# An eight-expert block on eight cores: earlier row transposes, final norms taken from expert 5's state, and a last product in parts

### Which function is being tuned?

```python
def _L0_ffn_ref(x, choice_w, w1, w2):
    E = choice_w.shape[0]                      # 8
    k = S * N_EXPERT_CAPACITY // E             # 512 rows for each expert
    probs = jax.nn.softmax(jnp.einsum('bsd,ed->bse', x, choice_w), axis=-1)
    G, I = jax.lax.top_k(jnp.swapaxes(probs, -1, -2), k)
    x_in = jnp.take_along_axis(x[:, None, :, :], I[..., None], axis=2)
    h = jax.nn.silu(jnp.einsum('bekd,edf->bekf', x_in, w1))
    x_mlp = jnp.einsum('bekf,efd->bekd', h, w2)
    out = jnp.zeros_like(x).at[b_idx, I].add(G[..., None] * x_mlp)
    return out

x = _layernorm(x + _L0_attn_ref(x, ...), axis=-1)
x = _layernorm(x + _L0_ffn_ref(x, choice_w, w1, w2), axis=-1)
```

### What does the change do?

The transposes of expert e+1 move one row tile ahead (from expert 1 on): the first stands ahead of the four row tiles, the others behind tiles 0 to 2. The sixteen tiles of `accd` are loaded once experts 0 to 5 are in it, normed in ScalarE's stream during experts 6 and 7 and stored plainly, eight at a time in eight buffers. Expert 6's rows are gathered, added, normed into `n6` (the space of two `w1` buffers), written back unnormed for expert 7, and their normed form is put over the plain rows once all plain stores have landed; expert 7's rows are put over these. The last row tile of expert 7 is computed in column parts of 512, 256 and 256, and expert 7's rows are normed by VectorE (GpSimd gives the power). The last two `w2` loads move from the SP queue to GpSimd's. The row indices that left out expert 7 (`dve_rest`, `pool_put`) go.

```diff
@@ -210 +210 @@
     ysc = ar.alloc("ysc", 4 * D, M4, F32)
     g.d["ysc"] = cols(ysc, D, 4)
     own = ar.alloc("fin", 8 * D, M4, F32)
-    lent = [g.d[n][i].bitcast(F32)[:, D * j:D * (j + 1)] for n in ("w1r", "w2r") for i in (2, 3) for j in range(2)]
-    g.d["fin"] = cols(own, D, 8) + lent
+    g.d["fin"] = cols(own, D, 8)
+    g.d["n6"] = [g.d["w1r"][i].bitcast(F32)[:, D * j:D * (j + 1)] for i in (2, 3) for j in range(2)]
     g.d["ste"] = [own[:, 0:4 * D], own[:, 4 * D:8 * D], ysc]
     for n, shp, dt in (
...
@@ -1358 +1346 @@
     return g.PS[k % 6]
-def pe_last(g, T, pss):
-    for nh in range(2):
+def pe_last(g, T):
+    e, tm = E - 1, 3
+    T.wait_ge(g.a_gx.sem, g.a_gx.at(e, 3))
+    for k, (lo, hi) in enumerate(LAST_PARTS):
         for kk in range(16):
-            w2 = g.w2r[(4 * (E - 1) + kk // 4) % 6].rearrange("p (kk q) -> p kk q", kk=4)
-            mm = T.matmul(pss[nh][:, 0:512], g.h_fm[kk][:, 384:512], w2[:, kk % 4, 512 * nh:512 * (nh + 1)],
+            w2 = g.w2r[(4 * e + kk // 4) % 6].rearrange("p (kk q) -> p kk q", kk=4)
+            mm = T.matmul(last_bank(g, tm, k)[:, 0:hi - lo], g.h_fm[kk][:, 384:512], w2[:, kk % 4, lo:hi],
                           start=(kk == 0), stop=(kk == 15))
-        mm.then_inc(g.pe_f2.sem, g.pe_f2.up(E - 1, 3) if nh == 1 else g.pe_f2.up(E - 1, 3, "half"))
+        mm.then_inc(g.pe_f2.sem, g.pe_f2.up(e, tm, k))
 def pe_moe(g, T):
...
@@ -1395 +1385 @@
                     pe_list(g, T, 1 + t // 16, t % 16)
             elif e + 2 < E:
                 pe_list(g, T, e + 2, m)
+        if 0 < e < E - 1:
+            pe_gx(g, T, e + 1, 0)
         for tm in range(4):
             pss = [pe_bank(g, T, 24 * e + 16 + 2 * tm + nh) for nh in range(2)]
             if (e, tm) == (E - 1, 3):
-                pe_last(g, T, pss)
+                pe_last(g, T)
                 continue
             for kk in range(16):
                 Q = 4 * e + kk // 4
...
@@ -1408 +1400 @@
                         s = g.a_e0 if Q < 2 else g.p_e0
                         T.wait_ge(s.sem, s.at(4 + Q))
                     elif kk % 4 == 0:
-                        T.wait_ge(g.d_w2[Q % 6].sem, g.d_w2[Q % 6].at(Q))
+                        T.wait_ge(w2_sig(g, Q).sem, w2_sig(g, Q).at(Q))
                 w2 = g.w2r[Q % 6].rearrange("p (kk q) -> p kk q", kk=4)
                 for nh in range(2):
                     mm = T.matmul(pss[nh][:, 0:512], g.h_fm[kk][:, 128 * tm:128 * (tm + 1)],
                                   w2[:, kk % 4, 512 * nh:512 * (nh + 1)], start=(kk == 0), stop=(kk == 15))
             mm.then_inc(g.pe_f2.sem, g.pe_f2.up(e, tm))
-            if e + 1 < E:
+            if e == 0:
                 pe_gx(g, T, e + 1, tm)
+            elif e + 1 < E and tm < 3:
+                pe_gx(g, T, e + 1, tm + 1)
 def dve_moe(g, V):
...
@@ -1431 +1425 @@
             for t in range(NT):
                 dve_onehot(g, V, e + 2, t)
             dve_list(g, V, e + 2)
-        if e == 0:
-            dve_rest(g, V)
+        if e == E - 2:
+            for t in range(4):
+                dve_fin(g, V, t)
+        if e == E - 1:
+            for t in range(8, NT):
+                dve_fin(g, V, t)
         for tm in range(4):
-            if e == E - 1 and tm == 0:
-                for t in range(NT):
-                    V.wait_ge(g.d_fl[t // 2].sem, g.d_fl[t // 2].at(t | 1))
-                    dve_norm(g, V, "out", t, g.fin[t], g.fnc[:, 2 * t:2 * t + 2])
             if e == E - 1:
                 dve_last(g, V, tm)
                 continue
...
@@ -1447 +1441 @@
                     V.wait_ge(g.d_gy.sem, g.d_gy.at(e, 3))
                 for nh in range(2):
                     dve_add(g, V, e, tm, nh)
+                V.wait_ge(g.v_f2.sem, g.v_f2.at(e, 2 * tm + 1))
+                dve_row(g, V, NT + tm, g.ysc[tm])
+                if tm == 0:
+                    for t in range(4, 8):
+                        dve_fin(g, V, t)
                 continue
             if e > 0:
                 V.wait_ge(g.d_sc[tm].sem, g.d_sc[tm].at(e - 1))
...
@@ -1457 +1456 @@
                                 op0=ALU.mult).then_inc(g.v_f2.sem, g.v_f2.up(e, 2 * tm + nh))
+def out_stats(g, V, t, src, parts):
+    i = OUT_ORDER.index(t)
+    st = g.lnst[i % 4]
+    if i >= 4:
+        V.wait_ge(g.v_mv.sem, g.v_mv.at("out", OUT_ORDER[i - 4]))
+    for k, (lo, hi) in enumerate(parts):
+        op = V.bn_stats(out=st[:, 6 * k:6 * (k + 1)], in_=src[:, lo:hi])
+    return st, op
+def out_mean(g, V, t, st, op):
+    op.then_inc(g.v_bn.sem, g.v_bn.up("out", t))
+    V.wait_ge(g.v_bn.sem, g.v_bn.at("out", t))
+    V.bn_aggr(out=g.fnc[:, 2 * t:2 * t + 2], in_=st).then_inc(g.v_mv.sem, g.v_mv.up("out", t))
+def dve_row(g, V, t, src):
+    st, op = out_stats(g, V, t, src, ((0, 512), (512, 1024)))
+    out_mean(g, V, t, st[:, 0:12], op)
+def dve_fin(g, V, t):
+    V.wait_ge(g.d_fl[t % 8].sem, g.d_fl[t % 8].at("in", t))
+    dve_row(g, V, t, g.fin[t % 8])
 def dve_add(g, V, e, tm, nh):
     y = g.ysc[tm][:, 512 * nh:512 * (nh + 1)]
     V.scalar_tensor_tensor(out=y, in0=g.PS[(24 * e + 16 + 2 * tm + nh) % 6][:, 0:512],
...
@@ -1464 +1490 @@
                            op1=ALU.add).then_inc(g.v_f2.sem, g.v_f2.up(e, 2 * tm + nh))
+LAST_PARTS = ((0, 512), (512, 768), (768, 1024))
+def last_bank(g, tm, k):
+    return g.PS[6] if k == 2 else g.PS[(24 * (E - 1) + 16 + 2 * tm + k) % 6]
 def dve_last(g, V, tm):
-    e = E - 1
+    e, t, y = E - 1, NT + 4 + tm, g.ysc[tm]
     if tm == 0:
         V.wait_ge(g.d_gy.sem, g.d_gy.at(e, 3))
-    st = g.lnst[tm]
-    V.wait_ge(g.v_mv.sem, g.v_mv.at("out", NT - 4 + tm))
-    for nh in range(2):
-        V.wait_ge(g.pe_f2.sem, g.pe_f2.at(e, tm, "half") if (tm, nh) == (3, 0) else g.pe_f2.at(e, tm))
-        dve_add(g, V, e, tm, nh)
-        V.wait_ge(g.v_f2.sem, g.v_f2.at(e, 2 * tm + nh))
-        op = V.bn_stats(out=st[:, 6 * nh:6 * (nh + 1)], in_=g.ysc[tm][:, 512 * nh:512 * (nh + 1)])
-    op.then_inc(g.v_bn.sem, g.v_bn.up("out", NT + tm))
-    V.wait_ge(g.v_bn.sem, g.v_bn.at("out", NT + tm))
-    V.bn_aggr(out=g.fnc[:, 2 * (NT + tm):2 * (NT + tm) + 2], in_=st[:, 0:12]).then_inc(g.v_mv.sem, g.v_mv.up("out", NT + tm))
+    i = OUT_ORDER.index(t)
+    V.wait_ge(g.v_mv.sem, g.v_mv.at("out", OUT_ORDER[i - 4]))
+    st = g.lnst[i % 4]
+    parts = LAST_PARTS if tm == 3 else ((0, 512), (512, 1024))
+    for k, (lo, hi) in enumerate(parts):
+        V.wait_ge(g.pe_f2.sem, g.pe_f2.at(e, tm, k) if tm == 3 else g.pe_f2.at(e, tm))
+        V.scalar_tensor_tensor(out=y[:, lo:hi], in0=last_bank(g, tm, k)[:, 0:hi - lo],
+                               scalar=g.gcol[:, 4 * e + tm:4 * e + tm + 1], in1=y[:, lo:hi], op0=ALU.mult,
+                               op1=ALU.add).then_inc(g.v_f2.sem, g.v_f2.up(e, 2 * tm + k))
+        V.wait_ge(g.v_f2.sem, g.v_f2.at(e, 2 * tm + k))
+        op = V.bn_stats(out=st[:, 6 * k:6 * (k + 1)], in_=y[:, lo:hi])
+    out_mean(g, V, t, st[:, 0:6 * len(parts)], op)
+    V.wait_ge(g.v_mv.sem, g.v_mv.at("out", t))
+    V.tensor_scalar(out=g.fnc[:, 48 + t:49 + t], in0=g.fnc[:, 2 * t + 1:2 * t + 2], scalar1=EPS_LN, scalar2=None,
+                    op0=ALU.add).then_inc(g.v_ve.sem, g.v_ve.up(tm))
+    V.wait_ge(g.p_ln.sem, g.p_ln.at("out", t))
+    V.tensor_scalar(out=y, in0=y, scalar1=g.fnc[:, 2 * t:2 * t + 1], scalar2=g.fnc[:, 96 + t:97 + t],
+                    op0=ALU.subtract, op1=ALU.mult).then_inc(g.v_ap.sem, g.v_ap.up(tm))
 def act_gx(g, A, e, c):
...
@@ -1523 +1565 @@
                 A.wait_ge(g.pe_f2.sem, g.pe_f2.at(e - 1, 3))
             A.activation(out=g.h_fm[m], in_=g.PS[(24 * e + m) % 6][:, 0:512],
                          func=AF.Silu).then_inc(g.a_f1.sem, g.a_f1.up(e, m))
-            if e == E - 1 and m in (9, 11, 13, 15):
-                act_fin(g, A, m // 2 - 4)
+            if e == E - 1 and m in FIN_AFTER:
+                act_fin(g, A, FIN_AFTER[m])
         for i in range(4):
             if e + 1 < E:
                 act_gx(g, A, e + 1, i)
+            if e == E - 2 and i in (1, 2):
+                for t in range(4 * (i - 1), 4 * i):
+                    act_fin(g, A, t)
+        if e == E - 2:
+            for t in range(NT, NT + 3):
+                act_fin(g, A, t)
 def pool_gather(g, P, e):
...
@@ -1561 +1609 @@
             if tm == 0 and e > 0:
                 for j in range(4):
                     P.wait_ge(g.d_sc[j].sem, g.d_sc[j].at(e - 1))
-            put = dict(out=g.accd[:, :], out_offset=IndirectOffsetOnAxis(g.idxc[:, 4 * e + tm:4 * e + tm + 1], 0),
-                       in_=g.ysc[tm], in_offset=None)
-            if e < ADDED:
-                P.indirect_dma_start(compute_op=ALU.add, **put).then_inc(g.d_sc[tm].sem, g.d_sc[tm].up(e))
-            else:
-                P.indirect_dma_start(**put).then_inc(g.d_sc[tm].sem, g.d_sc[tm].up(e))
-        if e + 2 < E:
-            pool_gather(g, P, e + 2)
-        if ADDED <= e + 1 < E - 1:
-            pool_rows(g, P, e + 1)
+            P.indirect_dma_start(out=g.accd[:, :],
```

(142 more changed lines are left out.)

### Where does the old version spend its time?

How to read it: one execution, slowest core, us unless ns; L and a number is a source line. 1 busy time by engine, 2 the same in 40 slices (tenths; PEclk the granted TensorE clock), 3 DMA queues, 4 the chain that set the end, 5 groups by cost and what they waited for, 6 DMA issues and landing times.

```text
span 1126.6 us, 20991 instructions; the slowest of 8 cores (1103.9 to 1126.6 us)
## 1 busy us (share of the span) xinstructions
PE 976.1 (87%) x6351; PEld 524.2 (47%) x6471; DVE 503.8 (45%) x1186; ACT 529.0 (47%) x877; POOL 314.7 (28%) x419
## 2 busy tenths in 40 slices
PE   3988979899989999989702899999999999999981
PEld 1455545556555656545402344444444444444430
DVE  3456656667666667776657222120202020202362
ACT  2566657666656766778844312222221212131351
POOL 1123334444544432222101232031303021231134
PEclk9999999999999999999955899999999999999996
DMA  9986988976887775336785999999898989893894
GB/s 249 170 158 138 158 179 168 180 178 151 155 183 168 156 160 138 123 124 235 250 291 216 276 163 208 218 213 213 172 227 159 231 153 240 145 296 94 291 347 163
DMA packets 48602, 217.95 MB, mean 193 GB/s; under 512 B 6133, under 2 KB 6133, under 8 KB 39152
## 3 DMA queue, kind: packets, MB, share of 16 engines
q0 software_dynamic: 23728, 101.46, 50.8%
q1 hardware_dynamic: 24768, 115.15, 29.5%
HBM read 219.50 MB, written 67.11 MB: 254 GB/s over the span
## 4 chain that ended last, share of the span: by engine, by line
PE 64%; DMA 17%; issue 6%; DVE 5%; POOL 3%; ACT 3%; SPq 1%; DVEq 0%; POOLq 0%; ACTq 0%; another core or an unknown queue 0%
PE ps L1390 17%; PE ps L1414 17%; PE ps L516 9%; DMA w<-AR 6%; DMA AR<-w 5%; PE ps L561 3%; PE ps L1026 3%; DMA AR<-accd 2%; PE ps L593 2%; PE ps L796 1%; PE ps L786 1%; DMA AR<-wkT 1%; PE ps L1336 1%; DMA AR<-hsT 1%; DVE AR L1232 1%
## 5 line engine op out<-in xcount | busy, mean ns | idle before, releaser
L1390 PE MATMUL ps<-AR 128*128 128x512 bf16 x1000 | 226.4, 382 | 13.0 <-ACT AR L1488 11.6
L1414 PE MATMUL ps<-AR 128*128 128x512 bf16 x969 | 216.6, 379 | 1.2
L516 PE MATMUL ps<-AR 128*128 128x512 bf16 x753 | 180.2, 382 | 1.3 <-issue 0.4
L1390 PEld LDWEIGHTS ps<-AR 128*128 128x128 bf16 x1024 | 93.3, 98 | 121.3 <-issue 15.8
L1524 ACT ACTIVATE AR<-ps 128x512 bf16<-128x512 f32 x128 | 76.1, 597 | 155.5 <-PE ps L1390 153.2
L1414 PEld LDWEIGHTS ps<-AR 128*128 128x128 bf16 x992 | 95.7, 98 | 111.3
L1488 ACT ACTIVATE AR<-ps 128x1024 bf16<-128x1024 bf16 x32 | 32.7, 1023 | 188.7 <-PE ps L1336 188.5
L516 PEld LDWEIGHTS ps<-AR 128*128 128x128 bf16 x768 | 71.8, 98 | 72.8 <-issue 2.8
L1454 DVE TENSOR_SCALAR AR<-ps,gcol 128x512 f32<-128x512 f32 x48 | 33.8, 746 | 144.7 <-PE ps L1414 144.7
L1567 POOL DMA_INDIRECT accd<-AR,idxc x24 | 38.1, 1586 | 152.6 <-DVE AR L1454 104.0
L550 DVE CAST AR<-ps 128x512 bf16<-128x512 f32 x96 | 65.8, 686 | 30.6 <-PE ps L516 30.3
(11 more groups left out here) (184 smaller groups left out, 1511.8 us busy)
## 6 DMA issues: line engine op xcount, KB each, us to landing
AR<-w POOLq DMA_DIRECT2D x56, 512.0 KB, 7.4
w<-AR SPq DMA_DIRECT2D x56, 512.0 KB, 4.2
AR<-w POOLq DMA_DIRECT2D x28, 1024.0 KB, 19.4
AR<-w SPq DMA_DIRECT2D x28, 1024.0 KB
AR<-w SPq DMA_DIRECT2D x8, 2048.0 KB, 16.0
AR<-hs SPq DMA_DIRECT2D x16, 512.0 KB, 4.9
accd<-AR SPq DMA_DIRECT2D x16, 512.0 KB, 3.4
AR<-accd SPq DMA_DIRECT2D x16, 512.0 KB, 11.1
```

The costliest lines, as they stand in the source:

```text
L516: mm = T.matmul(ps[:, 0:512], w[:, kk, 128 * (i % 2):128 * (i % 2 + 1)], g.hs_fm[b][:, 512 * kk:512 * (kk + 1)], start=(kk == 0), stop=(kk ...
L1390: mm = T.matmul(ps[:, 0:512], w1[:, kk, 128 * (m % 4):128 * (m % 4 + 1)], xe[:, KTOP * kk:KTOP * (kk + 1)], start=(kk == 0), stop=(kk == 7))
L1414: mm = T.matmul(pss[nh][:, 0:512], g.h_fm[kk][:, 128 * tm:128 * (tm + 1)], w2[:, kk % 4, 512 * nh:512 * (nh + 1)], start=(kk == 0), stop=( ...
```

### How long did it take before?

| what | before |
|---|---|
| time, median of 3 runs (lowest to highest) | 1127.25 us (1126.98 to 1129.89) |
| span of the profiled execution, slowest core | 1126.6 us |
| spans of the eight cores | 1103.9 to 1126.6 us |
| TensorE matmul busy | 976.1 us (87%) |
| VectorE, ScalarE, GpSimd busy | 503.8, 529.0, 314.7 us |
| product with `w1`, L1390 | x1000, 382 ns each, idle before 13.0 us, of it 11.6 us for ScalarE L1488 |
| product with `w2`, L1414 | x969, 379 ns each, idle before 1.2 us |

### Did it help?

The kernel now needs 0.99% more time.

The changed kernel took 1139.28 us (median of 4 runs, 1135.4 to 1140.81); the kernel before, beside it, 1128.35. The ratio is 1.0099, 95% interval 1.0072 to 1.0126: slower by 1%. Medians in this document count every execution; the ratios leave out the few in which one half of the chip ran at a lower granted clock, so a ratio is not always the quotient of two medians.

A forecast was written before the change was run, and what follows sets the result against it. TensorE was taken as the bound through the expert stage, with a different path at the end. Gains of 8.2 + 3.5 + 1.7 + 9.7 = 23.1 us gave about 1104 us; predicted 1103 us, range 1094 to 1112.

The forecast's parts named there:

- slack of tens of microseconds: Beside expert 6's weights: the loads, stores and reloads of all sixteen tiles were expected to have this much time to spare.
- The adverse case: Late tile transfers hold up VectorE's bank emptying or expert 7's gather some 28 us, about 1132 us; slower given 0.04.
- The transposes: Six expert boundaries from expert 1 on: moving them one block ahead hides a 1.37 us copy wait each, about 8.2 us.
- The tail: After the last product: 14 us to the end of the span instead of 23.8, so 9.7 us gained.
- The stall ahead of the last product and its slow run: End of expert 7: 3.5 us gained for the stall, 1.7 us for the product running 8.75 us instead of 7.07.

### Why was the prediction wrong?

**Main cause.** The change makes expert 7 depend on the whole state having been read: sixteen tiles are loaded (eight, then each reload behind a store), only then may expert 6's rows be put back, and only then may expert 7's be gathered, all in GpSimd's one sequence. On the slowest core GpSimd waited 22.25 us for the reads, ScalarE 21.93 us for the scales (the factors of a norm) that GpSimd computes behind that wait, and TensorE 14.12 us for ScalarE. A kernel without the put-back and its wait (so without expert 6's part in the rows that expert 7 shares) took 0.9960 of the time of the kernel before instead of 1.0099, 1125.94 us. That run took away the wait, the order and the four transfers of the put-back together, so it does not tell them apart. It is no faster than the kernel before with nothing but the early transposes (0.9959), so the other parts of the change together were worth nothing even then. What their gain failed on is argued, not shown by a run of its own: with the put-back gone the reads still came late, ScalarE waited 12.42 us for the scale of tile 12 and TensorE 6.56 us for ScalarE, and moving the norms of tiles 4 to 7 behind the last copy of expert 7's transposes as well gave nothing more (0.9969).

**The step that failed** is "slack of tens of microseconds": the prediction expected the loads, stores and reloads of the sixteen tiles, moved beside expert 6's weights, to have that much time to spare. It took the norms and stores as work that vanishes from the tail, and priced their new place at nothing. In that place they cost 5.7 us in the gap ahead of expert 7 and 18.4 us from its first w1 product to its first w2 product (mean of eight cores), against 15.9 us won elsewhere (7.0 in experts 0 to 6, 1.6 in the w2 products of expert 7, 7.3 in the tail). The adverse case had been named (late loads hold the engines, 1132 us) and the kernel took 1139.28.

**Why slack was the wrong question.** ScalarE does the Silus that empty TensorE's banks and the final norms in one order. After the Silu that began at 1052.16 it reached a norm whose scale came at 1074.40; finished products stood in the banks meanwhile. The Trainium skill ("PSUM — Partial Sum Buffer", Engine vs sequencer instructions) says that the queues of ScalarE, VectorE and GpSimd are strictly first in, first out; the trace agrees, with 21.93 us at that norm. But moving those norms behind the last Silu, or these and the ones ahead of expert 7, won only 3 to 4 us (1135.93 and 1134.91 us, ratios 1.0067 and 1.0075), hardly clear of the noise. The wait moved to w2 (5.70 us) and to the tail (14.3 to 28.5 us): GpSimd gathered expert 7's rows, and then put expert 6's, as late as before. So most of TensorE's waiting ran beside GpSimd's sequence, which was as long.

**Why the tiles were late.** The first eight reads went out between 995.68 and 1000.93; the seventh reached VectorE at 1033.28. This, and not the put-back, is behind the 7.33 us ahead of expert 7: the scales of tiles 4 to 7 wait for it, the gap is still 7.2 us with the put-back gone, and it falls to 0.3 us when their norms stand behind the copies. No run made these first reads earlier. From 990 to 1010 us the DMA engines' share was 0.99 and from 1010 to 1037 it was 0.94, with the last weights beside the tiles; a store issued at 1022.58 released its reload only at 1035.83, 13 us later. The Trainium skill ("DMA: Bandwidth & Descriptors", Issuing engines are not separate DMA queues) says that transfers of all issuing engines interleave on the same 16 engines; these shares fit that. With buffers of their own, so that no reload waits for a store, the put-back came 11 us earlier and the ratio fell from 1.0099 to 1.0034.

**What was right.** The transposes were priced at 8.2 us: experts 0 to 6 became 7.1 us shorter and the wait ahead of expert 7 went; alone they gave 4.6 us by the ratio; the tail gave 3.3 us back, and the rest of the difference is not traced. The tail was priced at 14 us and measured 14.2 to 14.3 us on every core, against 18.5 to 25.5 before. The stall ahead of the last product and its slow run were priced at 5.2 us, from the slowest core; over eight cores the w2 products won only 1.6 us (31.1 to 29.6), so that term was too large.

### What carries over to other kernels?

Work moved off the tail has a price where it lands: list for each moved instruction what it waits for, and what stands behind it in the same engine's order. An instruction whose input hangs on a chain of DMAs does not belong ahead of the instructions that empty the bottleneck's buffers, and a new write-after-read on shared state (put back only when all has been read) is a step of the critical path until a trace shows otherwise. When one wait is removed and the time barely moves, follow the next one: here the waits for ScalarE's norms inside expert 7, for the last w2 loads and for expert 7's rows all hung on GpSimd's sequence.

### What did the runs show of the hardware?

A 512 KB store beside the weight loads held its buffer for 13 us (1022.58 to 1035.83); the sixteen reads of 512 KB tiles took 9.0 us in the median, which hides two kinds: of the first eight, issued together by 1000.93, the seventh was used at 1033.28, and of the reloads, issued one by one, the last went out by 1060.09 and was used at 1066.21. In the stretches with the waits of 7.33 and 14.12 us the mean granted clock was 0.86 and 0.73, and the 72 products behind the first wait took 17.86 us, 248 ns each, against 221 ns (7.07 us for 32) at 1.00. The first product of expert 0 began anywhere from 611 to 625 us on the eight cores of the changed kernel, and 609 to 624 before: a spread as large as the change's effect, ahead of all that it touches.
